# A vision-transformer layer with a mixture of experts: gate weights spread by SBUF copies, experts in two token groups

**Profiler page.** How to read it: one execution, slowest core, us unless ns; L and a number is a source line. 1 busy time by engine, 2 the same in 40 slices (tenths; PEclk the granted TensorE clock), 3 DMA queues, 4 the chain that set the end, 5 groups by cost and what they waited for, 6 DMA issues and landing times.

```text
span 97.1 us, 2592 instructions; the slowest of 8 cores (94.5 to 97.1 us)
## 1 busy us (share of the span) xinstructions
PE 83.4 (86%) x868; PEld 64.4 (66%) x868; DVE 52.7 (54%) x129; ACT 30.9 (32%) x88; POOL 22.9 (24%) x53
## 2 busy tenths in 40 slices
PE   2983989999999999979769989999999999997400
PEld 2332768688888788868469768967778867874200
DVE  3070068644698567664769478767920492001860
ACT  0016042142426668654522678512123100000000
POOL 5983036561320000030464404000000000000360
PEclk9998599999999999999999999999999999999985
DMA  0969999998000000000000000000000000000013
GB/s 5 201 156 291 258 281 349 377 340 304 37 0 0 7 3 7 0 0 7 0 3 0 0 7 3 0 7 0 0 0 0 7 0 0 0 0 0 0 34 95
DMA packets 2449, 6.74 MB, mean 69 GB/s; under 512 B 381, under 2 KB 1254, under 8 KB 2310
## 3 DMA queue, kind: packets, MB, share of 16 engines
q1 hardware_dynamic: 2292, 6.50, 23.4%
q10 hardware_dynamic: 146, 0.09, 0.6%
HBM read 6.28 MB, written 0.31 MB: 68 GB/s over the span
## 4 chain that ended last, share of the span: by engine, by line
PE 74%; DMA 7%; issue 5%; DVE 5%; POOL 2%; ACT 1%; POOLq 1%; SPq 0%; DVEq 0%; ACTq 0%
PE ps L722 17%; PE ps L565 10%; PE ps L596 9%; DMA wp<-in_wp 7%; PE ps L644 7%; PE ps L617 6%; PE ps L655 6%; PE ps L632 5%; PE ps L714 2%; PE ps L672 2%; PE ps L682 2%; PE ps L575 2%; PE ps L584 2%; POOL rstd L308 1%; POOL ve L306 1%
## 5 line engine op out<-in xcount | busy, mean ns | idle before, releaser
L722 PE MATMUL ps<-xw,we 128*128 128x296 f32 x64 | 17.1, 418 | 0.0
L722 PEld LDWEIGHTS ps<-xw,we 128*128 128x128 f32 x64 | 11.8, 190 | 3.5 <-issue 0.2
L306 POOL TENSOR_SCALAR ve<-mv 111x1 f32<-111x1 f32 (+1 forms) x6 | 1.1, 191 | 50.1 <-DVE mv L1019 31.7
L565 PE MATMUL ps<-wp,xT 128*111 128x256 f32 (+1 forms) x36 | 10.4, 437 | 2.0 <-DMA wp<-in_wp 2.0
L420 ACT ACTIVATE pT<-ps 101x296 f32<-101x296 f32 x16 | 6.5, 416 | 9.3 <-PE ps L644 9.3
L565 PEld LDWEIGHTS ps<-wp,xT 128*111 128x111 f32 (+1 forms) x36 | 6.7, 200 | 4.1 <-issue 2.5
L928 DVE TENSOR_REDUCE mx<-ps 101x16 f32<-101x592 f32 x8 | 6.2, 773 | 4.7 <-PE ps L632 4.6
L644 PE MATMUL ps<-cst,prob 101*101 101x101 f32 x64 | 7.8, 259 | 0.0
L916 DVE SCALAR_TENSOR_TENSOR kz<-ps,cst 128x444 f32<-128x444 f32 (+2 forms) x10 | 6.6, 707 | 1.9 <-PE ps L596 1.8
L406 ACT ACTIVATE vbd<-ps 37x256 f32<-37x256 f32 x16 | 6.2, 387 | 4.3 <-PE ps L617 4.2
L644 PEld LDWEIGHTS ps<-cst,prob 101*101 101x101 f32 x64 | 6.7, 168 | 1.1 <-issue 0.6
(11 more groups left out here) (98 smaller groups left out, 124.8 us busy)
## 6 DMA issues: line engine op xcount, KB each, us to landing
we<-in_we SPq DMA_DIRECT2D x1, 2048.0 KB, 17.8
wp<-in_wp SPq DMA_DIRECT2D x2, 384.0 KB, 7.7
wa<-in_wa SPq DMA_DIRECT2D x1, 768.0 KB, 12.6
wb<-in_wb SPq DMA_DIRECT2D x1, 768.0 KB, 14.0
xr<-in_xr SPq DMA_DIRECT2D x2, 336.0 KB, 9.8
rows<-in_rows SPq DMA_DIRECT2D x1, 336.0 KB, 11.0
wa<-in_wa SPq DMA_DIRECT2D x1, 256.0 KB, 11.9
xr<-in_xr SPq DMA_DIRECT2D x1, 240.0 KB, 3.7
```

The source lines that it names most:

```text
L565: last = pe.matmul(bank(b)[0:XW[t], 0:D], xT[t][:, f, :], wp[:, f, :], start=(f == 0), stop=(f == FC - 1))
L722: last = pe.matmul(bank(SUM[c])[:, 0:NTOK], we[:, i, e * D + c * P:e * D + (c + 1) * P], xw[:, e, i, :], start=False, stop=(e == E - 1 and ...
```

**Starting point.**

| What | Value |
|---|---|
| median of 3 runs | 99.22 us |
| the profiled execution's own time | 100.09 us |
| its span, slowest of 8 cores | 97.1 us |
| spans of cores 0 to 7 | 97.1, 94.8, 94.9, 97.1, 94.9, 96.8, 94.5, 97.0 us |
| granted clock, the same cores | 0.967, 0.975, 0.983, 0.963, 0.976, 0.965, 0.977, 0.962 |
| PE busy | 83.4 us (86%) |
| DVE busy | 52.7 us (54%) |
| ACT busy | 30.9 us (32%) |
| POOL busy | 22.9 us (24%) |
| chain that ended last | PE 74%, DMA 7%, issue 5%, DVE 5% |

**Reference program.**

```python
z = layernorm(patches) @ W_proj + b_proj            # 36 patches of 768 -> 256
h = concat(cls_token, layernorm(z)) + pos_emb       # 37 tokens per image
h = layernorm(h + attention(h))                     # 16 heads of 16, post-norm
# second block: attention and experts side by side, no output projection
gate = softmax(h @ W_gate + b_gate)                 # 8 experts
top_g, top_i = top_k(gate, 2)
combine = sum(one_hot(top_i, 8) * top_g[..., None], axis=2)
expert_out = einsum('bsd,edf->bsef', h, W_experts) + b_experts
moe = einsum('bsef,bse->bsf', expert_out, combine)
out = layernorm(h + attention2(h) + moe)
```

**Change tried.**

- The gate weights stay float32. Each of 16 DMA copies reads one expert's row of `combT` and writes it on all 128 partitions of `cb`; VectorE reads them there. Selector, rounding and rest go.
- Experts and offsets run for tiles 0 and 1 (185 tokens), then for tile 2 (111). Each group has one bank for both halves of the features, cleared by a product with zeros; sum, turn back and statistics of tiles 0 and 1 stand ahead of the end of the second group.
- Attention's output in the second block is turned on TensorE and added to the tokens on VectorE.
- The choice of the two experts moves from GpSimd to VectorE.
- The first block's queries and keys go in two batches (it was three), the second block's in three (it was two).
- Patch weights are loaded in thirds; the warming matmuls have 400 columns (they had 512); ScalarE has an early Exp; the order of every engine and the PSUM banks are new.

```diff
-BATCHES = (((0,), (1,), (2,)), ((0, 1), (2,)))
+BATCHES = (((0, 1), (2,)), ((0,), (1,), (2,)))
-IDLE = 512
+GROUPS = ((0, 1), (2,))
+IDLE = 400
...
+            def spread_weights(k):
+                n0, n1 = COLS[k]
+                sp.wait_ge(c_sb, GROUPS[k][-1] + 1)
+                for e in range(E):
+                    sp.dma_start(cb[:, e, n0:n1], combT[e:e + 1, n0:n1].unsqueeze(1).to_broadcast([1, P, n1 - n0])).then_inc(in_cb[k][e], 16)
...
-            def choose(t):          # GpSimd
...
+                dve.tensor_copy(topf[0:m, t, :], topi[0:m, t, 0:TOP]).then_inc(topf_made, 1)
...
+                dve.tensor_tensor(chosen[0:m, t, 0:TOP, :], iota[0:m, :].unsqueeze(1).to_broadcast([m, TOP, E]),
+                                  topf[0:m, t, :].unsqueeze(2).to_broadcast([m, TOP, E]), ALU.is_equal).then_inc(pick_made, 1)
+                dve.wait_ge(pick_made, t + 1)
+                dve.tensor_tensor(chosen[0:m, t, TOP, :], chosen[0:m, t, 0, :], chosen[0:m, t, 1, :], ALU.add).then_inc(chosen_made, 1)
...
-            def add_attended(p):
-                pe.wait_ge(o_sb, pair_no(1, p) + 1)
-                place = ident[0:BOTH, :].rearrange("p (i q) -> p i q", i=2)[:, :, 0:S]
-                for c in range(DC):
-                    last = pe.matmul(bank(SUM[c])[:, PT * p:PT * (p + 1)], osb[:, p, c * P:(c + 1) * P], place, start=False, stop=False)
-                last.then_inc(at_ps, 1)
...
-            def spread_weights(e):
...
-                pe.matmul(bank(SPREAD[e])[:, 0:NTOK], selw[:, e, :], combS[0:LO_ROW + E, :], start=True, stop=True).then_inc(sp_ps, 1)
+            def clear(k):
...
+                pe.matmul(bank(SUM[k])[:, 0:DC * (n1 - n0)], nought[:, 0:P], nought[:, 0:DC * (n1 - n0)], start=True, stop=True)
+            def experts(k, e):
+                n0, n1 = COLS[k]
+                pe.wait_ge(xw_made, E * k + e + 1)
...
+                    to = bank(SUM[k])[:, c * (n1 - n0):(c + 1) * (n1 - n0)]
                     for i in range(DC):
+                        last = pe.matmul(to, we[:, i, e * D + c * P:e * D + (c + 1) * P], xw[:, e, i, n0:n1],
+                                         start=False, stop=True, skip_group_check=True)
...
             gates(0)
+            turn_outputs(0, 3)
+            queries(1, 0)
+            keys(1, 0)
             values(1, 0)
             project(2)
             turn_tokens(1, 1)
+            scores(1, 0)
...
+            experts(0, 7)
+            experts(1, 0)
             turn_back(0)
             turn_back(1)
+            experts(1, 1)
...
+            experts(1, 7)
             turn_back(2)
...
+            def weighted(k, e):
+                n0, n1 = COLS[k]
+                dve.wait_ge(in_cb[k][e], 16)
+                dve.tensor_tensor(xw[:, e, :, n0:n1], tT[1][:, :, n0:n1], cb[:, e, n0:n1].unsqueeze(1).to_broadcast([P, DC, n1 - n0]),
                                   ALU.mult).then_inc(xw_made, 1)
+            def add_attended(p):
...
+                dve.tensor_tensor(to, src, to, ALU.add).then_inc(at_made, 1)
```

More of the change, by code:

```diff
@@ L50 @@
 PAIRS_OF_TILE = ((0,), (1, 2), (2, 3))
-BATCHES = (((0,), (1,), (2,)), ((0, 1), (2,)))
+ADDED = tuple(ps[-1] + 1 for ps in PAIRS_OF_TILE)
+BATCHES = (((0, 1), (2,)), ((0,), (1,), (2,)))
 GAIN_ROW = 96
@@ L58 @@
 BANK = 512
-LO_ROW, AGAIN_ROW = 32, 64
-WROWS = AGAIN_ROW + E
-IDLE = 512
+GROUPS = ((0, 1), (2,))
+COLS = tuple((ROW0[ts[0]], ROW0[ts[-1] + 1]) for ts in GROUPS)
+IDLE = 400
 VW = HD + 1
-C_GO, C_BIAS, C_BV, C_KM, C_SIGN, C_WG, C_SEL, C_ID, C_END = np.cumsum([0, 2 * FC, 8, 2 * DC, HG, 1, DC * E, E, P]).tolist()
+C_GO, C_BIAS, C_BV, C_KM, C_SIGN, C_WG, C_ID, C_END = np.cumsum([0, 2 * FC, 8, 2 * DC, HG, 1, DC * E, P]).tolist()
 R_POS, R_ADD, R_G2, R_BO = range(4)
 SCORES, OUT, SUM = (0, 1), 2, (3, 4)
[L71 to L84, removed]
+PIXELS = ((0, 1), (5, 6), (1, 7))
+STAT = (1, 1, 0)
+EMBED = (0, 3, 1)
+OUTPUTS = ((3, 7, 5, 6), (7, 6, 7, 5))
+TURNED = ((4, 6, 6), (7, 4, 5))
+QUERIES = ((3, 7), (5, 6, 7))
+KEYS = ((7, 5), (7, 7, 4))
+VALUES = ((5, 4, 6, 4), (3, 4, 6, 5))
+PROBS = (((3, 4), (5, 7), (6, 5), (4, 6)), ((3, 6), (6, 4), (5, 7), (5, 6)))
+PROJECT = (3, 3, 6)
+GATES = (4, 3, 5)
+WEIGHTS = (5, 3, 4)
+BACK = (7, 6, 5)
 def vit_layer(nc, a):
@@ L102, in vit_layer @@
         bg = sb("bg", [MOST, E])
-        be = sb("be", [WROWS, D])
+        be = sb("be", [P, D])
         wp = sb("wp", [P, FC, D])
@@ L113, in vit_layer @@
         idle = sb("idle", [P, IDLE])
+        spare = sb("spare", [P, 1])
         half = sb("half", [MOST, 2])
@@ L156, in vit_layer @@
         chosen = sb("chosen", [FULL, TILES, TOP + 1, E])
[L157 to L161, removed]
+        comb = sb("comb", [FULL, TILES, P])
+        nought = sb("nought", [P, DC * max(n1 - n0 for n0, n1 in COLS)], F32R)
+        combT = sb("combT", [P, NTOK])
+        cb = sb("cb", [P, E, NTOK])
         xw = sb("xw", [P, E, DC, NTOK])
@@ L173, in vit_layer @@
         in_x = [sem(f"in_x{t}") for t in range(TILES)]
[L174 to L178, removed]
+        in_cb = [[sem(f"in_cb{k}_{e}") for e in range(E)] for k in range(len(GROUPS))]
+        in_wp = [sem(f"in_wp{k}") for k in range(3)]
+        idle_made, gaps_made, gains_made, mvx_zero, half_made, probs_zero, y_zero, comb_zero, nought_made, iota_made = map(
+            sem, ("idle_made", "gaps_made", "gains_made", "mvx_zero", "half_made", "probs_zero", "y_zero", "comb_zero", "nought_made",
+                  "iota_made"))
+        values_zero, ones_made, table_in = map(sem, ("values_zero", "ones_made", "table_in"))
         pix_ps, pixd_sb, pixa_sb, stat_made, mean_made, ve_made, dev_made, st_ps, st_sb, emb_ps, sums_sb, u_ps = map(
@@ L191, in vit_layer @@
                   "grec_made", "comb_made"))
-        crhi_made, crlo_made, c_ps, c_sb, behi_made, be_made, off_ps, sp_ps, xw_made, ex_ps, at_ps, b_made, y_sb = map(
-            sem, ("crhi_made", "crlo_made", "c_ps", "c_sb", "behi_made", "be_made", "off_ps", "sp_ps", "xw_made", "ex_ps", "at_ps", "b_made",
+        c_ps, c_sb, xw_made, ex_ps, at_made, b_made, y_sb = map(
+            sem, ("c_ps", "c_sb", "xw_made", "ex_ps", "at_made", "b_made",
                   "y_sb"))
@@ L237, in _ @@
             patch_weights(1)
+            patch_weights(2)
             pixels(1)
@@ L247, in _ @@
             sp.dma_start(we[:, :, :], a["we"]).then_inc(in_we, 16)
+            spread_weights(0)
+            spread_weights(1)
             store(0)
@@ L314, in last_rstd @@
                 inverse_root(t, mv4_made, mv4, ve4_made, ve4, rstd4_made, rstd4)
-            def choose(t):
[L317 to L328, removed]
             def residual_tokens():
@@ L336, in _ @@
             later_zeros()
-            selections()
             deviation(0)
@@ L446, in weights_out, with first_use @@
                 act.wait_ge(c_ps, t + 1)
[L447 to L451, removed]
+                act.activation(combT[:, n0:n0 + m], bank(WEIGHTS[t])[:, 0:m], ACT.Copy).then_inc(c_sb, 1)
+            def first_use():
+                act.wait_ge(idle_made, 1)
+                act.activation(spare[:, :], idle[:, 0:1], ACT.Exp).then_inc(table_in, 1)
             act.dma_start(cst[:, :], a["cst"]).then_inc(in_cst, 16)
             act.dma_start(sums[GAIN_ROW + 2:STATS_END, :], a["bp"]).then_inc(in_bp, 16)
+            first_use()
             gained(0)
+            sums_out()
             stats_out(0)
-            sums_out()
             gained(1)
@@ L460, in _ @@
             stats_out(1)
+            stats_out(2)
             tokens_out(0, 0)
-            stats_out(2)
-            round_offsets()
-            queries_out(0, 0)
             tokens_out(0, 1)
             values_out(0, 0)
+            queries_out(0, 0)
+            values_out(0, 1)
             tokens_out(0, 2)
+            exps(0, 0)
             queries_out(0, 1)
-            exps(0, 0)
-            queries_out(0, 2)
-            values_out(0, 1)
             probs_out(0, 0, 0)
+            probs_out(0, 0, 1)
             exps(0, 1)
-            probs_out(0, 0, 1)
             values_out(0, 2)
-            values_out(0, 3)
-            exps(0, 2)
             probs_out(0, 1, 0)
@@ L480, in _ @@
             outputs_out(0)
+            exps(0, 2)
+            values_out(0, 3)
             probs_out(0, 2, 0)
+            probs_out(0, 2, 1)
+            outputs_out(1)
             exps(0, 3)
-            probs_out(0, 2, 1)
             probs_out(0, 3, 0)
-            outputs_out(1)
             probs_out(0, 3, 1)
@@ L489, in _ @@
             outputs_out(3)
+            gate_exps(0)
+            queries_out(1, 0)
             values_out(1, 0)
-            gate_exps(0)
             tokens_out(1, 1)
-            round_weights(0)
+            weights_out(0)
+            exps(1, 0)
+            queries_out(1, 1)
             gate_exps(1)
-            queries_out(1, 0)
-            weights_out(0)
             tokens_out(1, 2)
             values_out(1, 1)
[L499 to L504, removed]
```

(276 more changed lines are left out.)

38 lines of the change are left out of this document (5 added, 33 removed).

**After the run.** Run time went up by 24.6%.

The kernel took 124.0 us (median of 4 runs, 122.97 to 124.21) against 99.37 us before: ratio 1.246, 95% interval 1.236 to 1.256. It is slower by a quarter. Ratios and intervals compare fast runs alone; medians are of all runs of a kernel. The span of the slowest core rose from 97.1 to 122.4 us.

A forecast was written before the change was run, and what follows sets the result against it. TensorE was taken to bound the kernel from 59.5 us to the last expert, with the three-tile tail behind. Sum: 99.2 - 1.3 - 2.0 - 1.8 - 0.4 + 1.3 = 95.0 us, range 92.6 to 98.4.

The forecast's parts named there:

- Copies and VectorE's fuller order: At the 16 copies of 128 short rows each and VectorE's order: TensorE waits somewhere, 1.3 us back.
- The way to the other side: Copies land late at VectorE's first product, TensorE starves, its clock falls some 4 us: 101 us; slower by over 1%: 0.09.
- The tail: Behind the last expert: with two tiles finished under the second group's matmuls, 2.0 us less.
- The clock: At 48.7 to 53 us: tile 0's queries and keys fill idle steps, dip gone on most cores, slowest 1.8 us faster.
- TensorE's own work: Spreads and attended pairs go; turning, divided experts, unrounded offsets and clearing add time: net 1.3 us less.
- Loading in thirds and shorter warming: At the patch weights' loading and the warming matmuls: together 0.4 us less.

**Why the prediction was wrong.**

The main cause of the outcome: each copy that spreads an expert's gate weights reads one SBUF partition 128 times, and such a copy moved only 23 to 27 GB/s at three sizes (55.5, 92.5 and 148 KB), though the 16 DMA engines stood at 66 to 78% busy. Sixteen copies of 1.21 MB in all took from 58.5 to 102.3 us, and the last experts wait for the last copy. With the same copies reading sixteen partitions the kernel took 95.97 us; with one early load of other numbers in place of the copies 95.22 us; and with copies of this kind alone put into the kernel before, in place of its spreading matmuls, 127.3 us. The Trainium skill, SBUF — State Buffer, section "Door 1: The DMA port swizzle", puts the eight partitions of a port at about 27 GB/s together; the 26 to 27 GB/s of the two larger sizes agree, and an estimate by that page, 94,720 bytes / 27.2 GB/s = 3.5 us a copy, meets the 3.6 us of the trace.

The prediction's steps, one by one:

- Copies and VectorE's fuller order "should make TensorE wait somewhere: 1.3 us back". This is the step that failed. It gave the copies a lump sum and never priced one by its source. They cost 28.8 us (124.0 against 95.2 without them).
- The way to the other side, named in one sentence: copies land late, VectorE stands in its fixed order at a product with attention's steps behind it, TensorE starves and its clock falls. The mechanism was right and the size wrong: 101 us was given, 124 came. VectorE's last product, at 102.4 us, had the last pair's division behind it; TensorE waited 16 us for that; and the matmuls that followed ran slowly: 16 expert instructions in 4.17 us at half clock (1.2 GHz), where the kernel with sixteen source partitions took 2.15 us at 2.4 GHz. TensorE had been idle just before. The rows give the stretch, its length, the busy time of PE, PEld, DVE, ACT and POOL, the granted clock, and the share and GB/s of DMA:

```profile
90.00:102.00 12.00, 0.00 (x0) 0.00 (x0) 2.64 (x7) 0.00 (x0) 0.00 (x0) 0.62 0.65 27
102.00:109.00 7.00, 5.27 (x22) 5.30 (x23) 1.90 (x6) 0.00 (x0) 0.00 (x0) 0.50 0.00 0
```

Between those two kernels the last product lies 25.0 us apart (102.39 and 77.44), the spans 27.8 us (122.4 and 94.6). So 25.0 of the 27.8 us lie ahead of the last product, where VectorE waits for copies, and 2.8 us behind it, 2.0 of them in those 16 instructions.

- The tail, 2.0 us less: right. From the last expert matmul to the end of the span it was 97.1 - 89.2 = 7.9 us before and 122.4 - 116.4 = 6.0 us after.
- The clock, 1.8 us off the slowest core by filling idle time ahead of a dip at 48.7 to 53 us: the dip is gone on all eight cores. The granted clock is 1.00 there everywhere, also with sixteen source partitions, where the kernel before had 0.60 on cores 3, 5 and 7. Cores with the dip took 96.8 to 97.1 us before; without the copies seven of eight take 91.3 to 91.9. Two things were missed. Core 0 also took 97.1 us before, without this dip. From its chain of waits, and its rows by stretch:

```profile
8.79 2.85 PE ps L565 x6
...
7.00:13.00 6.00, 4.21 (x13) 3.07 (x14) 1.48 (x4) 1.99 (x4) 0.89 (x2) 0.72 0.99 271
...
48.70:53.00 4.30, 3.59 (x25) 3.25 (x25) 3.35 (x13) 0.89 (x5) 2.47 (x9) 1.00 0.01 2
```

Its low clock (0.72 in the mean of 7 to 13 us) came behind a wait of 2.0 us for the patch weights, and its first six patch matmuls took 2.85 us where the others took 1.51. So the dip was not all that made a slowest core. And that the filled idle time is what removed the dip is argued, not shown: in the kernel before, cores 1 and 3 were both busy for 3.35 of the 4.70 us ahead of it, and only core 3 had the dip. Core 3 is busy for 4.41 us of them now.

- TensorE's own work, 1.3 us less: the price of an instruction was right (0.160 us over 185 columns, estimated at 0.17; 0.112 over 111), but there are 64 instructions to divide, not 32, at 0.02 us each (0.160 + 0.112 - 0.252): 1.3 us where the sum had 1.0. By this the net gain is nearer to 1.0; no run takes this part alone.
- Loading in thirds and shorter warming, 0.4 us less: not seen in the time. In the traces with 400 columns one or two cores ran the first twelve patch matmuls in 4.3 to 4.6 us instead of 2.8, and the one core in each that ended last was among them. With 512 columns again none of the eight cores traced did, and the median stayed at 96.0 us. No run takes the loading in thirds back.

Without the copies and the wait for them the sum would have been 99.2 - 1.3 - 2.0 - 1.8 - 0.4 = 93.7 us; 95.2 was measured. The rest of the change gives 3.8% rather than 5.5%. The lag of the core with the slow start, 1.7 us behind the next (93.6 and 91.9 us), is of the size of the difference; that it is the reason is not shown, as the run that removed slow starts by longer warming was no faster.

**What to carry to other kernels.**

Price a DMA by the SBUF partitions that it reads, not only by its bytes and rows: here one source partition gave 26 GB/s, and replicating the row on sixteen partitions, which made each of three VectorE instructions 0.1 us longer (0.35 us instead of 0.22 to 0.23), took the median landing from 9.6 to 2.2 us. Take the sixteen at a distance rather than side by side: one copy alone then moved at 174 to 209 GB/s instead of 88 to 100, though the kernel's time did not tell them apart (95.97 and 96.66 us). Where an engine with a fixed order waits for a transfer, price the transfer first and look at what stands behind the wait: a late copy stopped attention as well as the experts. And where a kernel is slower by far more than any term of a sum, run the whole change without its newest part: here it showed at once that the rest was worth 4%.

**What the runs showed of the hardware.**

Copies that read one SBUF partition 128 times moved 23 to 27 GB/s at three sizes. A packet (most of 740 bytes) took 0.279 us in the mean from one partition, 0.062 us from sixteen neighbouring ones and 0.046 us from sixteen at a distance of eight. The limit looks shared by neighbours: one copy alone moved at 88 to 100 GB/s from sixteen neighbouring partitions and at 174 to 209 GB/s from sixteen at a distance of eight. Copies from partitions 0 to 3 followed each other at that rate without gaining from their overlap, and so did those from 4 to 7, while at the step from partition 3 to 4 the rate rose for 0.7 us to as much as 125 GB/s.

Every traced kernel with the change shows one VectorE cast of two numbers per partition that takes 0.98 us or more instead of 0.17, and in each it ends with a GpSimd addition. The timeline of the kernel whose copies read sixteen partitions:

```profile
53.81 1.17 POOL L324 TENSOR_TENSOR tb<-tT,cst 128x592 f32<-128x592 f32 x1 [2.81 <-ACT tT L372]
54.03 0.98 DVE L955 CAST topf<-topi 111x2 f32<-111x2 uint32 x1
```

The cast starts 0.2 us behind the addition and ends with it. The Trainium skill, SBUF — State Buffer, section "Who interferes with whom", tells of a port pair that VectorE and GpSimd share, with one of them fully blocked; these rows fit that, but no run here took the addition away.
